# Attention over sorted edges on one core: a running maximum with fewer operations, its transposes and the sums placed elsewhere in the step

**Profile.** The page is one execution under the profiler, slowest core; times in us unless marked ns, Lnnn a source line. Parts: engine busy times, 40 slices in busy tenths (PEclk is TensorE's granted clock), DMA queues, the critical chain, the costliest instruction groups (busy, mean ns, idle before and its releaser), DMA issues. The chain is left out here.

```text
span 3059.3 us, 30599 instructions
## 1 busy us (share of the span) xinstructions
PE 1892.8 (62%) x6768; PEld 1396.9 (46%) x6768; DVE 2060.8 (67%) x3765; ACT 1255.4 (41%) x2954; POOL 1828.5 (60%) x1707
## 2 busy tenths in 40 slices
PE   0045555554899966776777677618666776777650
PEld 0034434442677733555555555404455555555530
DVE  5541111110566477999999999767899999999957
ACT  0012333332000135566656665415655666566621
POOL 0337777777000216877777777443877777777715
PEclk9977776767999977888888888758788888888855
DMA  2125453543888224333333333212433333333412
GB/s 65 21 61 123 118 122 117 120 119 87 245 263 263 77 82 116 100 92 92 95 93 91 97 90 96 29 50 84 108 93 96 92 94 96 90 96 91 81 49 79
DMA packets 208685, 311.55 MB, mean 102 GB/s; under 512 B 33554, under 2 KB 167615, under 8 KB 208544
## 3 DMA queue, kind: packets, MB, share of 16 engines
q0 software_dynamic: 64512, 171.82, 21.4%
q1 hardware_dynamic: 144031, 138.16, 18.0%
HBM read 243.69 MB, written 72.63 MB: 103 GB/s over the span
## 5 line engine op out<-in xcount | busy, mean ns | idle before, releaser
L952 POOL DMA_INDIRECT gath<-gather_table,SRCI x880 | 998.4, 1135 | 258.9 <-issue 223.8
L1009 PE MATMUL p_sums<-gath,OH 128*128 128x272 f32 x1760 | 632.7, 520 | 439.5 <-DVE gath L933 436.2
L1009 PEld LDWEIGHTS p_sums<-gath,OH 128*128 128x128 f32 x1760 | 418.1, 249 | 578.3 <-issue 474.6
L525 POOL DMA_INDIRECT rows_by_src<-gath,node x440 | 430.8, 979 | 180.2 <-issue 128.1
L971 PE MATMUL p_expd<-node,OHT 128*128 x1760 | 484.7, 425 | 37.8 <-ACT OHT L1139 36.0
L501 PE MATMUL p_expd<-X,OHT 128*128 x880 | 325.4, 537 | 237.7 <-DVE OHT L488 237.4
L971 PEld LDWEIGHTS p_expd<-node,OHT 128*128 128x128 f32 x1760 | 392.2, 224 | 125.5 <-issue 45.1
L1145 ACT ACTIVATE work<-work 128x1024 f32<-128x1024 f32 x220 | 231.5, 1052 | 364.2 <-DVE work L1027 364.1
L501 PEld LDWEIGHTS p_expd<-X,OHT 128*128 128x128 f32 x880 | 227.5, 270 | 334.9 <-issue 292.1
L933 POOL TENSOR_TENSOR gath<-gath 128x512 f32<-128x512 f32 x220 | 234.1, 1067 | 186.6 <-ACT gath L1172 183.9
L491 DVE CAST gath<-SRCI 128x4 f32<-128x4 int32 x110 | 22.3, 203 | 478.9 <-DMA rows_by_src<-gath,node 478.8
(11 more groups left out here) (238 smaller groups left out, 2210.2 us busy)
## 6 DMA issues: line engine op xcount, KB each, us to landing
gath<-rows_by_src SPq DMA_DIRECT2D x122, 514.0 KB, 4.6
LBC<-local_rows SPq DMA_DIRECT2D x330, 128.0 KB, 3.1
gath<-gather_table,SRCI POOLq DMA_INDIRECT x880, 3.0
rows_by_src<-gath,node POOLq DMA_INDIRECT x440, 4.0
gather_table<-gath SPq DMA_DIRECT2D x50, 132.0 KB, 1.8
node<-gather_table SPq DMA_DIRECT2D x10, 640.0 KB, 7.3
x<-X SPq DMA_DIRECT2D x5, 640.0 KB, 4.0
gath<-x SPq DMA_DIRECT2D x1, 3200.0 KB, 17.7
```

What stands on the lines that cost most here:

```text
L525: pool.indirect_dma_start(sup_d[:, :], bass.IndirectOffsetOnAxis(POSI[:, i:i + 1], 0), U[:, q % 4, g, :], None, bounds_check=EP - 1, oob_i ...
L952: pool.indirect_dma_start(ROWS[:, i % (RING * G), 0:XW], None, tab_d[:, :], bass.IndirectOffsetOnAxis(SRCI[:, i:i + 1], 0)).then_inc(gathe ...
L1009: ins = pe.matmul(sums[g // 2][:, 0:RW], OH[:, a % 2, g, :], slots(a, g, g + 1)[:, 0, :], start=(g % 2 == 0), stop=(g % 2 == 1))
```

**Starting point.**

| what | value |
|---|---|
| median of 3 runs | 3060.56 us (3052.45 to 3061.17) |
| profiled execution, its own time | 3061.07 us |
| its span | 3059.3 us |
| DVE busy | 2060.8 us, 67% of the span |
| PE busy | 1892.8 us, 62% |
| POOL busy | 1828.5 us, 60% |
| ACT busy | 1255.4 us, 41% |
| from 1400 to 1700 us (inside the first attention loop): DVE / POOL / PE / ACT busy | 276.7 / 232.7 / 211.1 / 184.7 us of 300 |

**Task.**

```python
xl = (x @ Wl).reshape(n, H, C)          # H = 8 heads, C = 32
xr = (x @ Wr).reshape(n, H, C)
e = jax.nn.leaky_relu(xl[src] + xr[dst], NEG_SLOPE)
score = jnp.einsum('ehc,hc->eh', e, att)
smax = jax.ops.segment_max(score, dst, num_segments=n)
ex = jnp.exp(score - smax[dst])
denom = jax.ops.segment_sum(ex, dst, num_segments=n)
alpha = ex / jnp.maximum(denom[dst], 1e-16)
out = jax.ops.segment_sum(alpha[:, :, None] * xl[src], dst, num_segments=n)
```

**Change tried.** The column masks are gone: gathered rows of edges that do not exist come from an extra row of the table whose linear part is -1e30. Per-chunk constant lines are prepared once, stored in DRAM and loaded by SP for each chunk. DVE's addition of the mask, a one-hot line, several copies and small operations on one partition go; ACT makes one copy for each chunk in place of four. In PE's program the transposes of the carried values and the transpose of the final maxima now stand behind the group's sums instead of ahead of them. In DVE's program the two additions of the sums stand on either side of the weighing, and the subtraction of the maximum stands at the end of the same step as the second scans. LAG goes from 8 to 7.

```diff
-LAG = 2 * WG
+LAG = 2 * WG - 1
+LINE = H * (K + 1) + P
...
-        tab_d = dram("gather_table", [NP, XW], FP32)
+        tab_d = dram("gather_table", [NP + 1, XW], FP32)
+        line_d = dram("chunk_lines", [NW, LINE], FP32)
...
-                    dve.tensor_scalar(MK, VAL, -1.0, BIG, ALU.add, ALU.mult)
                     dve.scalar_tensor_tensor(PV2, LC, NOWHERE, VAL, ALU.add, ALU.mult)
-                    dve.tensor_scalar(PS, PS, float(NP - 1), None, ALU.min)
+                    dve.scalar_tensor_tensor(PS, PS, -float(NP), VAL, ALU.add, ALU.mult)
                     link(dve.scalar_tensor_tensor(PP, PP, -SKIP, VAL, ALU.add, ALU.mult))
                     dve.tensor_scalar(PP, PP, SKIP, None, ALU.add)
+                    dve.tensor_scalar(PS, PS, float(NP), None, ALU.add)
...
                     dve.wait_ge(scan_ev, BANKS)
-                    dve.tensor_copy(STATIC[:, 3, :], RST[:, :, 0]).then_inc(firsts, 1)
-                    dve.tensor_reduce(STATIC[:, 0, :], RST[:, :, 0:P], AX, ALU.min)
-                    link(dve.tensor_reduce(STATIC[:, 1, :], RST[:, :, 1:P], AX, ALU.min))
-                    dve.wait_ge(shifted, 1)
-                    link(dve.tensor_copy(STATIC[:, 2, :], psum_off[:, 0:NW]))
-                    dve.tensor_tensor(STATIC[:, 1, :], STATIC[:, 1, :], STATIC[:, 2, :], ALU.add)
+                    dve.tensor_reduce(LOWC, RST[:, :, 0:P], AX, ALU.min).then_inc(lows_ready, 1)
+                    link(dve.memset(LINES, -BIG))
+                    dve.memset(NO_EDGE[:, 0:D], 0.0)
+                    dve.memset(NO_EDGE[:, D:XW], -BIG).then_inc(edge_ready, 1)
+                    dve.wait_ge(turned, 1)
+                    link(dve.tensor_copy(NEAR, psum_off[0:NW, P:P + 1]))
+                    dve.tensor_copy(LINES[:, 0:H * (K + 1)].rearrange("p (h k) -> p h k", h=H)[:, :, 1:K + 1],
+                                    psum_off[0:NW, 0:P].rearrange("p (h k) -> p h k", h=H))
+                    dve.tensor_scalar(LINES[:, H * (K + 1):], iota_row[0:NW, :], NEAR, 0.0, ALU.add, ALU.is_equal).then_inc(lines_ready, 1)
...
+                LASTS, FIRSTS = rows[0:1, 0:KX], rows[0:1, KX:2 * KX]
+                CARRIED, FACTOR, HANDED = rows[:, 2 * KX:2 * KX + 2], rows[:, 2 * KX + 2:2 * KX + 2 + H], rows[:, 2 * KX:2 * KX + 2 + H]
...
+                            if q % WG == 0:
+                                u = q // WG
+                                if u >= 2:
+                                    sp.wait_ge(handed, u - 1)
+                                sp.dma_start(LN[0:1, u % 2, :], line_d[u:u + 1, :]).then_inc(line_in[u % 2], 16)
...
                             if t + 1 < NG:
                                 expand(t + 1)
-                            u = t // WG - 1
-                            if 0 <= u < NW and t % WG == 0:
+                            u = chunk_at(t, WG)
+                            if u is not None:
+                                pe.wait_ge(scored, WG * u + groups(u))
                                 if u:
-                                    pe.wait_ge(handed, u)
-                                for k, row in enumerate((LOW_ROW, GAP_ROW, NEXT_ROW)):
-                                    pe.transpose(row, STATIC[:, k, u:u + 1], ident[:, :])
-                                pe.matmul(OPEN_ROW, STATIC[:, 3, u:u + 1], ident[:, 0:P].rearrange("p (h k) -> p h k", h=H)[:, :, 0],
-                                          start=True, stop=True).then_inc(statics, 1)
-                                pe.wait_ge(barred, u + 1)
-                                pe.transpose(BY_ROW, BARRED[:, :, :].rearrange("p h k -> p (h k)"), ident[:, :]).then_inc(by_row, 1)
-                            if 0 <= u < NW and t % WG == 1:
+                                    pe.wait_ge(shifted, 2 * u)
+                                pe.transpose(BY_ROW, SC[:, u % 2].rearrange("p h k -> p (h k)"), ident[:, :]).then_inc(by_row, 1)
+                            u = chunk_at(t, WG + 1)
+                            if u is not None:
                                 pe.wait_ge(ends_ready, u + 1)
-                                pe.transpose(LAST_ROW, FWD[:, P - 1:P], ident[:, :])
-                                pe.transpose(FIRST_ROW, BWD[:, 0:1], ident[:, :]).then_inc(in_rows, 1)
-                            if 0 <= u < NW and t % WG == 2:
-                                pe.wait_ge(carried, u + 1)
-                                pe.transpose(CARRIED[:, 0:1], LEFTS, ident[0:1, 0:1])
-                                pe.transpose(CARRIED[:, 1:2], RIGHTS, ident[0:1, 0:1])
-                                pe.wait_ge(drops, u + 1)
-                                pe.matmul(FACTOR, HOT[:, :], DROP, start=True, stop=True).then_inc(grow_ready, 1)
-                            if 0 <= u < NW and t % WG == 3:
-                                pe.wait_ge(maxima, u + 1)
-                                pe.transpose(FINAL, BWD[:, :], ident[:, :]).then_inc(final, 1)
+                                pe.transpose(by_head(LASTS)[:, :, 1:K + 1], FWD[:, P:P + 1], ident[:, :])
+                                pe.transpose(by_head(FIRSTS)[:, :, 1:K + 1], BWD[:, 0:1], ident[:, :]).then_inc(in_rows, 1)
                             a = t - LAG
                             if 0 <= a < NG:
                                 pe.wait_ge(hots, a + 1)
...
                                 for g in range(G):
                                     ins = pe.matmul(sums[g // 2][:, 0:RW], OH[:, a % 2, g, :], slots(a, g, g + 1)[:, 0, :], start=(g % 2 == 0), stop=(g % 2 == 1))
                                 ins.then_inc(summed, 1)
+                            if u is not None:
+                                pe.wait_ge(copied, u + 1)
+                                pe.transpose(CARRIED[:, 0:1], ENDS[:, 0:P], ident[0:1, 0:1])
+                                pe.transpose(CARRIED[:, 1:2], ENDS[:, P:2 * P], ident[0:1, 0:1])
+                                pe.matmul(FACTOR, LN[0:1, u % 2, KX:KX + P], DROP, start=True, stop=True).then_inc(grow_ready, 1)
+                            u = chunk_at(t, WG + 2)
+                            if u is not None:
+                                pe.wait_ge(maxima, u + 1)
+                                pe.transpose(FINAL, BWD[:, 0:P], ident[:, :]).then_inc(final, 1)
...
-                        def score(q):
+                        def product(q):
+                            if q == WG * (NW - 1):
+                                dve.memset(SC[:, (NW - 1) % 2, :, G * groups(NW - 1):], -BIG)
                             dve.wait_ge(relu_ready, 2 * q + 2)
                             TR = Tv[:, q % 2, :, :, 0:C]
                             dve.tensor_tensor(TR, TR, VEC[:, 2, :].rearrange("p (h c) -> p h c", h=H).unsqueeze(1).broadcast_to([P, G, H, C]),
                                               ALU.mult).then_inc(weighted, 1)
+
+                        def score(q):
+                            k = G * (q % WG)
                             dve.wait_ge(weighted, q + 1)
-                            at = G * H * (q % WG)
-                            dve.tensor_reduce(SC[:, q // WG % 2, at:at + G * H], T[:, q % 2, :].rearrange("p (g c) -> p g c", c=C + 1),
-                                              AX, ALU.add).then_inc(scored, 1)
-
-                        def bar(u):
-                            n = G * groups(u)
-                            dve.wait_ge(scored, WG * u + groups(u))
-                            if u:
-                                dve.wait_ge(shifted, 2 * u)
-                            dve.tensor_tensor(BARRED[:, :, 0:n], SC[:, u % 2, 0:n * H].rearrange("p (k h) -> p h k", h=H),
-                                              MASK[:, K * u:K * u + n].unsqueeze(1).broadcast_to([P, H, n]), ALU.add).then_inc(barred, 1)
+                            dve.tensor_reduce(SC[:, q // WG % 2, :, k:k + G].rearrange("p h k -> p k h"), Tv[:, q % 2], AX, ALU.add).then_inc(scored, 1)
 
                         def ends(u):
                             dve.wait_ge(by_row, u + 1)
                             if u:
                                 dve.wait_ge(final, u)
-                            dve.tensor_scalar(HOT[:, :], iota_row[0:1, :], NLOC[0:1, K * u:K * u + 1], 0.0, ALU.add, ALU.is_equal)
-                            link(dve.tensor_tensor_scan(FWD[:, :], RST[:, u, 0:P], BY_ROW, -BIG, ALU.add, ALU.max))
-                            dve.tensor_tensor_scan(BWD[:, ::-1], RST[:, u, 1:P + 1][:, ::-1], FWD[:, ::-1], -BIG, ALU.add, ALU.max).then_inc(ends_ready, 1)
+                            link(dve.tensor_tensor_scan(FWD[:, 1:P + 1], RST[:, u, 0:P], BY_ROW, -BIG, ALU.add, ALU.max))
+                            dve.tensor_tensor_scan(BWD[:, ::-1], RST[:, u, :][:, ::-1], FWD[:, ::-1], -BIG, ALU.add, ALU.max).then_inc(ends_ready, 1)
 
                         def carry(u):
+                            LOWS = LN[0:1, u % 2, 0:KX]
```

(146 more changed lines are left out.)

53 lines of the change are left out of this document (29 added, 24 removed).

**Outcome.** The kernel now needs 12.8% more time.

| what | before | changed |
|---|---|---|
| median | 3058.81 us (8 runs) | 3450.94 us (8 runs, 3443.86 to 3458.29) |
| ratio | | 1.1283, 95% interval 1.1268 to 1.1298 |
| profiled span | 3059.3 us | 3450.9 us |
| DVE busy | 2060.8 us, 67% | 2002.5 us, 58% |
| POOL busy | 1828.5 us, 60% | 1809.3 us, 52% |

(A chunk's length is the distance of two starts of DVE's subtraction: 1533.61 less 1504.16 us before, 1542.38 less 1505.25 us after.)

What follows compares the result with a forecast made beforehand. DVE was taken to bound the attention loops; 3.7 us saved against about 6.0 us of added waits gave a net loss of 2.0 to 2.3 us a chunk, times 56 about 110 us, a little less: 3160 us, between 3050 and 3250.

Steps and rivals of the forecast that it cites:

- the wait for the final maxima: DVE, after weighing and one addition, waits for PE's transpose behind the sums: about 3.5 us a chunk, formerly at most 0.8.
- The wait for the carried values: PE transposes them behind the sums, 0.9 us more, while DVE has only a 1.2 us add: about 2.8 us.
- POOL disturbs DVE less: Across the chunks, named as a reason the total comes out a little less than about 110 us; no size of its own.
- The terms of the saving: DVE's work in one chunk: mask addition, one-hot line, one-partition block, additions of sums and small things save 3.7 us.
- the scans on one partition and what goes with them: DVE's block on one partition: two scans and two small operations remain, 1.2 us of 2.48, so 1.3 go.
- the two additions of sums around the weighing: DVE's additions, 1.04 us ahead of the weighing, should cost about 0.7 around it: 1.4 us saved over four steps.
- The way to the other side: PE's sums at higher clock in 2 us, waits shrink, chunk about 0.7 us shorter: 3020 us; chance of faster 0.12.
- 2.0 to 2.3: Net loss in us for each chunk of four groups: about 6.0 of added waits against 3.7 saved.

**Why the prediction had the direction right and the size wrong.**

The prediction said: slower, because DVE would now wait for two transposes that PE makes only behind its sums; 3160 us, between 3050 and 3250. Measured were 3450.94 us. One of the two causes was named, the other was not; a loss of 101 us was forecast and one of 392 us measured.

**The main cause, shown.** In PE's program the transposes of the carried values and of the final maxima stand behind the group's sums. The sums wait for DVE's weighing and addition, and DVE's next instructions wait for the transposes, so for a while the two engines work in turn and not side by side. DVE waited 376.3 us for the final maxima (15.0 before) and 179.0 us for the carried values. With nothing but these transposes put back ahead of the sums the kernel took 2982.72 us instead of 3450.94: 468 us, more than the whole loss of 392 us. With only the final one put back it took 3193.50 us. With the final transpose moved behind the sums in the old kernel, and nothing else, that kernel took 3182.01 us instead of 3061.36. With all transposes put back ahead of the sums and SP's load of the constant lines moved four groups down, while all fewer operations stayed, it took 2952.05 us, 111 us less than the old kernel.

**The step that failed: the wait for the final maxima.** It was put at 0.2 + 2.9 + 0.4 = 3.5 us a chunk and measured 7.0 us (376.3 over 54). The sum held only what PE does once DVE is done, and took for granted that the sums' other operand, the one-hot matrices of ACT, would be ready. They were not. SP issues its transfers in the order of its program, and the change had put the load of a chunk's constant lines, with a wait for DVE's copy of the carried values, ahead of the local rows that ACT needs first. ACT stood still for 449.2 us, and in a chunk early in the first attention loop the sums began about 3 us late (DVE's addition ended at 1534.98, ACT's last operand came at 1538.09). With the load moved four groups down the wait was 3.8 us, near the 3.5 of the sum, and the kernel took 3304.52 us: 146 of the 291 us by which the forecast missed. The diff showed this wait of SP; the prediction did not price it. The Trainium skill, Perfetto Trace Analysis, section Sequencer Loop, lists what a sequencer does and begins with reading the next instruction. The trace agrees with such an order: SP's load of the lines waited for DVE's copy for 1785.8 us in all, and no load of local rows was issued past it. This wait of SP is not the price itself, as SP also waited 1412.4 us for ACT in the old kernel, at its loads of local rows; the price is what ACT lost by it. SP's own list of waits in the changed kernel:

```profile
SPq L955 <- DVE carries L1079: 1785.8, 52, 36.0
...
SPq L958 <- ACT OHT L1153: 24.0, 8, 5.4
```

**The wait for the carried values** was put at 2.8 us and measured 3.3 (179.0 over 54), and 3.7 with the lines loaded later. The sums were priced at their mean of 2.9 us; in the chunk above, behind pauses of PE of 4.01 and 6.17 us, they took 3.60 and 4.00 us, at a granted clock of 0.55 and 0.50. A row of the kernel before showed this already, with 3.96 us behind a pause of 4.20 us:

```profile
1526.78 3.96 PE L1009 MATMUL p_sums<-gath,OH 128*128 128x272 f32 x8 [4.20 <-DVE gath L933]
```

The granted clock of PE was 0.85 in the window from 1300 to 1750 us before and 0.76 after (1.00 is the level of 2.4 GHz and 0.50 that of 1.2 GHz), and the median of these matmuls 467 and 658 ns.

**POOL disturbs DVE less** was said in passing, and the reverse is true. The 56 first backward scans of the chunks took 23.8 us in the kernel before and 90.4 us after, the products 279.0 and 318.1 us, the weighings 188.9 and 155.5: together 72 us more. The lists of instructions have of the scans, before and after (busy us and mean ns of one, then idle time before them):

```profile
L1054 DVE TENSOR_TENSOR_SCAN backward<-RST,forward 128x128 f32<-128x128 f32 x56 | 23.8, 424 | 1.9
```

```profile
L1062 DVE TENSOR_TENSOR_SCAN backward<-RST,forward 128x129 f32<-128x129 f32 x56 | 90.4, 1614 | 1.9
```

The timeline of the changed kernel shows why:

```profile
1512.83 2.31 DVE L1049 TENSOR_TENSOR work<-work,VEC 128x1024 f32<-128x1024 f32 x1
...
1512.99 1.06 POOL L944 TENSOR_TENSOR gath<-gath 128x512 f32<-128x512 f32 x1
...
1519.22 1.91 DVE L1062 TENSOR_TENSOR_SCAN backward<-RST,forward 128x129 f32<-128x129 f32 x1
...
1519.77 1.06 POOL L944 TENSOR_TENSOR gath<-gath 128x512 f32<-128x512 f32 x1
```

A product that overlaps with POOL's weighing takes 2.31 us instead of 1.20; a scan 1.91 instead of 0.43. In the changed order POOL's weighings fall on other instructions of DVE than before. This agrees with the Trainium skill, SBUF — State Buffer, section Who interferes with whom, by which a DVE instruction with two SBUF inputs contends with a GpSimd instruction that reads SBUF. Sorted by overlap over the whole run of the changed kernel, 48 of these scans that meet a weighing of POOL take 1.81 us on average and 7 that meet none 0.43 us; 97 products that meet one take 1.76 us and 118 others 1.20 us; DVE's additions of gathered rows, which have one of their inputs in PSUM, take 1.22 us with a meeting and without. No run changed the meetings alone. In the kernel with the transposes ahead and the lines loaded later the scan takes 0.426 us and the product 1.21 us, but the weighing 1.22 us on average instead of 0.86: there the meetings fall on other instructions.

**What was right.** The terms of the saving held about as said: the scans on one partition and what goes with them took 0.94 us up to the next start (1523.80 to 1524.74), where 1.2 were estimated and 2.48 had stood; the two additions of sums around the weighing 0.70 us instead of 1.04. The way to the other side, PE's sums at the higher clock, did not come: they ran slower (the medians above).

What is left of the miss: with the lines loaded later the kernel stands 241 us above the old one, 4.3 us a chunk, where 2.0 to 2.3 were forecast. Of the 2.0 to 2.3 us between, 0.9 are the carried values (3.7 for 2.8), 0.3 the final maxima (3.8 for 3.5) and 1.3 the meetings with POOL (73.5 us over 56 in that kernel: scans 93.1 for 23.8, products 316.6 for 279.0, weighings 155.5 for 188.9). Together these are 2.5 us, which is slightly more than the difference. What is missing up to 392 us is SP's wait: 146 us, measured, and 5 us between the two measurements of the old kernel.

**What to carry to other kernels.**

For each instruction that one engine waits for, read what stands ahead of it in the other engine's program, and what that in turn waits for: a short transpose behind a block of matmuls can cost the whole block when the engine that feeds the block also waits for the transpose. Put short instructions on which the busiest engine waits ahead of long ones, and do the same check for the queue that only issues transfers: a load with a late wait must stand behind all loads that are needed sooner. Fewer operations on the busiest engine count only while it has work; here the same saving was 111 us faster in one order and 392 us slower in another.

**What the runs showed of the hardware that was not expected.**

- A wait between DVE instructions costs time even where the engine itself made the result: two additions of 0.43 us took 1.04 us to the next start with a wait behind each for its own end, and 0.35 us each in the changed kernel, where another instruction stands between them and what they wait for is long done. The Trainium skill, VectorE: DVE Perf Modes, section The DRAIN you can't avoid, reports eight copies to take the same time with and without semaphores between them; here the measurement decides. The same section says that an instruction which is not held starts earlier, and with that the 0.35 us agree.
- A DVE instruction with both inputs in SBUF lost up to 1.5 us where it met POOL's weighing of 1.06 us, and so more than the weighing lasts: the scan of 0.43 us became 1.91 us, the product of 1.20 us 2.31 us. In the kernel with the transposes ahead and the lines loaded later a subtraction of 8 elements on one partition took 0.84 us instead of 0.16; two weighings of DVE there took 3.90 and 5.15 us beside weighings of POOL of 4.05 us.
- POOL had hardly any slack left in that kernel: a chunk took 27.33 us, of which POOL's own instructions fill 22.95 us and the gaps ahead of its 16 gathers (0.16 us ahead of the first of four, 0.30 us ahead of the others) 4.2 us. Which of POOL and DVE binds that kernel was left open.
